# Expert stage of a graph-and-mixture layer: where the combining diagonals are built, and how a token's expert rows lie in memory

## The chip, the cores and the metric

One core of one Trainium2 chip runs the whole program. The metric is the device time of one execution in microseconds (us). The profile is one execution taken by the hardware profiler; its span goes from its first instruction to its last.

## The reference, cut to what matters

Input is x, 3125 tokens of 256 numbers. A graph part (two rounds of x @ W, a weighted sum over 50,000 edges, a layer norm) gives new rows x1. A mixture part follows; for each token of the normalised x1:

```python
gate_logits = x @ gate_w + gate_b                  # 16 experts
topk_vals, topk_idx = jax.lax.top_k(gate_logits, 2)
topk_w = jax.nn.softmax(topk_vals, axis=-1)
h = relu(x @ w1[e] + b1[e]); expert_out = h @ w2[e] + b2[e]
moe = sum over the two chosen experts of topk_w * expert_out
y = x + moe
out = x1 + ((y - mean(y)) / sqrt(var(y) + eps) * gamma + beta)
```

The change touches only the last two steps: the weighted sum of a token's two expert rows, and the way these rows travel.

## The kernel before, in words

The tokens are 25 tiles of up to 128 (`NT = 25`, `P = 128`); the last tile has `LAST = 53` tokens. Tile t, partition p is token 128 t + p.

**Graph part** (`gnn`). Most of the time goes here. Near its end it scatters, for each chosen pair of token and expert, two numbers into a table `home` (L718 to L725): the token's row, and the row in the DRAM tensor `planes` (in the profile `expert_rows_by_token`) to which the expert's result has to go. Both come from the tile `pair`, which GpSimd fills with iotas (L692, L693). Before the change, token 128 t + p of plane k has row k * 3200 + 128 t + p.

**Expert blocks** (`experts`, up to L2025). A block is 128 slots of one expert. For blocks 8 to 57 the engines do this, each in its own hand-written order:
- SyncE loads the block's two columns of `home` into `ids` (L1758). GpSimd gathers the token rows (L1704) and, five blocks later, scatters 128 result rows of 1 KB into `planes` (L204).
- TensorE turns the rows (L231), multiplies by w1 (L1792, 16 matmuls) and by w2 (L1805, 8 matmuls).
- ScalarE, in `next_block`, copies the next block's w1 into `w1s` (L1874), then the turned rows out of PSUM (L1880).
- VectorE applies bias and relu (L1967), adds row and bias (L1982) and the product (L1990), and behind block 14 computes the two gate weights `top_w` and raises `gate_set` (L2013 to L2015).

When the blocks are over, ScalarE builds the **diagonals** (L1908 to L1915): for tile t and plane k a 128 x 128 matrix with the gate weights of the tile's tokens on its diagonal, `ident * top_w`. There are `DIAGS = 12` tile slots, two matrices in each; the first 4 lie in `w1e`, the other 8 in the weight buffers `w1s`, and so wait for the last block's first product. GpSimd at that time sends the last rows and waits for their landing (L1728 to L1731), then reads a register and branches (L1733). The end of this instruction block (L1689) is a barrier of all engines.

**Combining** (`combine`).
- SyncE fetches the planes into SBUF in `GROUPS = (1, 2, 3, 4, 5, 5, 5)` tiles, plane 0 and plane 1 in turn (L2058 to L2065). The tile's 128 rows go to 128 partitions. In the last group the four full tiles are one DMA, and the 53 rows of tile 24 another (L2065). Then the same queue stores each finished tile (L2068).
- TensorE waits for a tile's group and sums the planes with two products with the diagonals (L2082); the last group counts as landed when all four of its DMAs have (L2077).
- VectorE computes mean and variance and subtracts and scales (L2115 to L2125), ScalarE the root and the scaling (L2090, L2100), and between them the diagonals of tiles 12 to 24, as slots come free (L2091 to L2096). GpSimd adds x1 (L2106). A last barrier (L2055) ends the program.

Of the kernel before, what the change touches and what calls it, by code (L numbers as in the profile page):

```python
# [24 lines left out]
ACT = mybir.ActivationFunctionType  # L25
AX_X = mybir.AxisListType.X

P = 128
# [4 lines left out]
NT = -(-N // P)  # L33
LAST = N - (NT - 1) * P
# [47 lines left out]

BANKS, BANK = 8, 512
GROUPS = (1, 2, 3, 4, 5, 5, 5)
XRING, DIAGS, OWN_DIAGS = 3, 12, 4
BLOCKS = (2 * N + EXPERTS * (P - 1)) // P
REGION = NT * P
EARLY, EARLY_IN, BY_ACT, EARLY_T = 8, 4, 6, 19
# [5 lines left out]
FIXED = 4  # L94
# [162 lines left out]
def gnn(nc, sem, g):  # L257
    x, src, dst, edge_weight = g["x"], g["src"], g["dst"], g["edge_weight"]
    ident, ones, below, eps = g["ident"], g["ones"], g["below"], g["eps"]
# [4 lines left out]
    w1e, b1e, b2e, xb, ids, zeros = (g[n] for n in ("w1e", "b1e", "b2e", "xb", "ids", "zeros"))  # L264
# [14 lines left out]
    with ExitStack() as ctx:  # L279
# [31 lines left out]
        lent = g["hidt"][:, :, :, :].rearrange("p s c q -> p (s c q)")  # L311
# [57 lines left out]
        at = PARTS * D + 3 * P + 1  # L369
# [6 lines left out]
        base = sb("base", [P, EXPERTS])  # L376
# [22 lines left out]
        pair = sb("pair", [P, 2, NT, 2], I32)  # L399
# [40 lines left out]
        routing = sem("routing")  # L440
# [32 lines left out]
        with nc.Block(no_gpsimd_drain=True) as block:  # L473
# [117 lines left out]
            def _(pool):  # L591
# [6 lines left out]
                                   base=0, pattern=[[-1, SH]], channel_multiplier=1).then_inc(picked_dst, 1)  # L598
                pool.affine_select(out=ident[:, :], in_=ident[:, :], compare_op=ALU.not_equal, fill=1.0,
                                   base=0, pattern=[[-1, P]], channel_multiplier=1).then_inc(consts, 1)  # L600
                pool.wait_ge(picked_dst, 1)
                pool.affine_select(out=pick[:, :], in_=pick[:, :], compare_op=ALU.not_equal, fill=4096.0,
                                   base=-SH, pattern=[[-1, SH]], channel_multiplier=1).then_inc(consts, 1)
# [12 lines left out]
                                   base=1 - CH, pattern=[[-CH, P // CH]], channel_multiplier=1).then_inc(late_consts, 1)  # L616

                pool.affine_select(out=below[:, :], in_=below[:, :], compare_op=ALU.is_gt, fill=0.0,
                                   base=0, pattern=[[1, P]], channel_multiplier=-1).then_inc(late_consts, 1)
# [70 lines left out]

                for k in range(2):
                    pool.iota(pair[:, k, :, 0], pattern=[[-P, NT]], base=(NT - 1) * P, channel_multiplier=1).then_inc(routing, 1)  # L692
                    pool.iota(pair[:, k, :, 1], pattern=[[P, NT]], base=k * REGION, channel_multiplier=1).then_inc(routing, 1)  # L693
                pool.iota(eids[:, :], pattern=[[1, EXPERTS]], base=0, channel_multiplier=0,
                          allow_small_or_imprecise_dtypes=True).then_inc(routing, 1)
                pool.iota(base[:, :], pattern=[[REGION, EXPERTS]], base=0, channel_multiplier=0,
# [13 lines left out]
                                   pattern=[[0, 1]], channel_multiplier=-1).then_inc(routing, 1)  # L710
# [913 lines left out]
def experts(nc, sem, g):  # L1624
    used = g["used"]
    ident, top_w, w_off, row_tile, totals, best, eg = (g[n] for n in ("ident", "top_w", "w_off", "row_tile", "totals", "best", "eg"))
    w_in, load_up, load_down = g["w_in"], g["load_up"], g["load_down"]
    gamma, gate_set = g["gamma"], sem("gate_set")
    x2_dram, home, planes = g["x2_dram"], g["home"], g["planes"]
# [3 lines left out]
    usual = BLOCKS - RARE  # L1633
    assert usual % 2 == 0 and usual > FIXED + ring and EARLY % 2 == 0
    USUAL, ALL = usual + EARLY, BLOCKS + EARLY
    w1e, b1e, b2e, xb, hidt, yb, ids = (g[n] for n in ("w1e", "b1e", "b2e", "xb", "hidt", "yb", "ids"))
    xt, taken, early_f, early_n, early_e = (g[n] for n in ("xt_e", "taken", "early_f", "early_n", "early_e"))
    ids_in, xb_in, y_out = g["ids_in"], g["xb_in"], g["y_out"]
    x_turned, xt_ready, h_ps, hidt_ready, out_ps, y_taken, y_ready = (
        g[n] for n in ("x_turned", "xt_ready", "h_ps", "hidt_ready", "out_ps", "y_taken", "y_ready"))  # L1640
# [9 lines left out]
    with ExitStack() as ctx:  # L1650
# [3 lines left out]
        with ExitStack() as inner:  # L1654
# [17 lines left out]
            one_on = sbi("one_on", [P, DYN])  # L1672
            gap = sbi("gap", [P, NT])
            early_skip = sbi("early_skip", [P, DYN])
            own_diag = w1e[:, :].rearrange("p (t k q) -> p t k q", k=2, q=P)
            gam = sbi("gam", [P, D])
            gb_in, diag_ready = sem("gb_in"), sem("diag_ready")
            lent = w1s[:, :, :, :].rearrange("p s c f -> p (s c f)").rearrange("p (t k q) -> p t k q", k=2, q=P)

            def diag(t, k):  # L1680
                at = t % DIAGS
                return own_diag[:, at, k, :] if at < OWN_DIAGS else lent[:, at - OWN_DIAGS, k, :]


            b_in, b2_in, b2_rest, counts, tv, table_ready, gap_ready, exp_ready = (
# [3 lines left out]
            with nc.Block(no_gpsimd_drain=True) as block:  # L1689
# [160 lines left out]
                @block.scalar  # L1850
                def _(act):
                    act.dma_start(b1r[TURN * KF:EXPERTS * KF, :], g["eb1"][0:EXPERTS - TURN].rearrange("e (c p) -> (e c) p", p=P)).then_inc(b_in, 16)
                    act.dma_start(b1r[0:TURN * KF, :], g["eb1"][EXPERTS - TURN:EXPERTS].rearrange("e (c p) -> (e c) p", p=P)).then_inc(b_in, 16)
                    early_xt(act, 4, px[0])
                    early_y(act, 2, py[0])
                    early_xt(act, 5, px[1])
                    early_relu(act, 4, ph[0])
                    early_y(act, 3, py[0])
                    early_xt(act, 6, px[0])
                    early_relu(act, 5, ph[1])  # L1860
                    early_y(act, 4, py[0])
                    early_xt(act, 7, px[1])
                    act.wait_ge(b1_ps, 1)
                    act.activation(b1t[:, :], pb, ACT.Copy).then_inc(b1_ready, 1)
                    act.wait_ge(ids_in[EARLY % IDS], 32)
                    load_b2(act, 0, FIXED, b2_in)
                    act.dma_start(gam[:, :], gamma.rearrange("(a d) -> a d", a=1).to_broadcast([P, D])).then_inc(gb_in, 16)
                    early_y(act, 5, py[1])
                    regs = [act.alloc_register(f"expert_a{k}") for k in range(2)]

                    def stage(k):

                        e = act.snap(regs[k], min_val=0, max_val=EXPERTS - 1)
                        act.activation(w1s[:, k, :, :].rearrange("p c f -> p (c f)"), w1[:, bass.ds(e * (KD * F), KD * F)],  # L1874
                                       ACT.Copy).then_inc(w1_ready, 1)

                    def copy_x(b, s):

                        act.wait_ge(x_turned, b + 1)
                        act.activation(xt[:, s, :, :].rearrange("p c q -> p (c q)"), px[s], ACT.Copy).then_inc(xt_ready, 1)  # L1880

                    def next_block(b):
                        late = b - EARLY
                        if late == FIXED:
                            act.wait_ge(table_ready, 1)
                            for k in range(EXPERTS // WGROUP):
                                act.wait_ge(w_in[k], 32 * WGROUP)
                        if late >= FIXED:
                            act.reg_load(regs[b % 2:b % 2 + 1], w_off[0:1, late - FIXED:late - FIXED + 1])
                        act.wait_ge(h_ps, b - 1)  # L1890
                        if late >= FIXED:
                            stage(b % 2)
                        copy_x(b, b % 2)

                    for b in range(EARLY, USUAL + 2):
                        next_block(b)
                        if b == EARLY + 1:
                            load_b2(act, FIXED, EXPERTS - TURN, b2_rest)
                            load_b2(act, EXPERTS - TURN, EXPERTS, b2_rest)
                        if b == EARLY + 2:  # L1900
                            act.wait_ge(gap_ready, 1)
                            act.activation(eg[:, :], gap[:, :], ACT.Exp).then_inc(exp_ready, 1)
                    with act.If(more(act, "act")):
                        for b in range(USUAL + 2, ALL):
                            next_block(b)
                        act.wait_ge(h_ps, ALL)
                        act.wait_ge(w1_ready, BLOCKS - FIXED)
                    act.wait_ge(gate_set, 1)  # L1908
                    for t in range(DIAGS):
                        if t == OWN_DIAGS:  # L1910
                            act.wait_ge(h_ps, USUAL + 1)
                            act.wait_ge(w1_ready, usual + 2 - FIXED)
                        for k in range(2):
                            ins = act.activation(diag(t, k), ident[:, :], ACT.Copy, scale=top_w[:, k, t:t + 1])
                        ins.then_inc(diag_ready, 1)  # L1915

                @block.vector
                def _(dve):
# [109 lines left out]
def combine(nc, sem, g, sb, diag, gam, gb_in, diag_ready):  # L2028
# [26 lines left out]
    with nc.Block() as block:  # L2055
        @block.sync
        def _(sp):
            for c, (at, n) in enumerate(zip(begins, GROUPS)):  # L2058
                full = n if at + n < NT else n - 1
                for k in range(2):  # L2060
                    r = k * REGION + at * P
                    sp.dma_start(ya[:, k, at:at + full, :],  # L2062
                                 planes[r:r + full * P, :].rearrange("(n p) d -> p n d", p=P)).then_inc(fetched[c], 16)
                    if full < n:
                        sp.dma_start(ya[0:LAST, k, NT - 1, :], planes[r + full * P:r + full * P + LAST, :]).then_inc(fetched[c], 16)  # L2065
            for d in range(NT):
                sp.wait_ge(done, d + 1)
                sp.dma_start(out[d * P:d * P + rows(d), :], res[0:rows(d), d, :]).then_inc(stored, 16)  # L2068
            sp.wait_ge(stored, 16 * NT)
# [80 lines left out]
```

## Time and profile before

| | us |
|---|---|
| median of 3 runs | 1179.08 (1175.92 to 1179.27) |
| the profiled execution's own time | 1175.62 |
| its span | 1173.9 |
| graph part and expert blocks, up to the barrier | 0 to 1130.2 |
| combining, up to the last add | 1130.2 to 1164.6 |

A profile view gives, for an instruction or a group, where it starts, how long it runs, how long its engine was idle just before and what ended that idle time. "SPq" is SyncE's queue, on which it issues DMAs; "PEld" is TensorE's loading of weights. A clock of 1.00 is 2.4 GHz, 0.50 is 1.2 GHz. "DMA share" is the mean busy share of the core's 16 DMA queues.

### The profile page before, as it was taken

The numbers are of one execution on the slowest core, as the hardware profiler recorded it, in microseconds if no ns is written. First come the engines' busy times: TensorE is split into PE (matmuls) and PEld (weight loads), VectorE is DVE, ScalarE is ACT, GpSimd is POOL, SyncE is SP. The second block draws the span as 40 slices with busy tenths as digits, with TensorE's granted clock in tenths as the row PEclk, the third lists the DMA queues.
The fourth block names the chain that finished last, engine by engine and source line by source line (L and its number), as shares of the span: only waits on it lengthen the run. The fifth ranks groups of instructions, "written<-read, shape, count | busy, mean of one in ns | idle before, by whom it ended". The sixth has DMA issues, their size and how long they took to land. (4 is left out here: it accounts for less than half of the span.)

```text
span 1173.9 us, 19637 instructions
## 1 busy us (share of the span) xinstructions
PE 1076.2 (92%) x6397; PEld 932.1 (79%) x6397; DVE 713.3 (61%) x2156; ACT 395.7 (34%) x930; POOL 617.2 (53%) x676
## 2 busy tenths in 40 slices
PE   3787889999999999699999999999998999999964
PEld 2666768888888888588787788888877899999953
DVE  8999991135444444325367777777777655545435
ACT  3758765312222222112222222222213243333365
POOL 5777777777777777771002221221126855555524
PEclk9975558999999999899999999999999999999988
DMA  6999940243443331322075444545457632222255
GB/s 224 311 382 377 361 170 2 80 153 113 134 148 113 118 108 57 113 75 95 8 289 185 156 170 166 167 169 175 148 152 258 190 117 73 73 70 73 73 163 182
DMA packets 81200, 181.56 MB, mean 155 GB/s; under 512 B 29617, under 2 KB 59142, under 8 KB 75078
## 3 DMA queue, kind: packets, MB, share of 16 engines
q1 hardware_dynamic: 49736, 152.34, 36.6%
q0 software_dynamic: 19776, 15.76, 5.4%
q10 hardware_dynamic: 11582, 12.14, 3.3%
q8 instruction: 55, 0.90, 0.3%
q14 instruction: 51, 0.42, 0.1%
HBM read 122.77 MB, written 57.41 MB: 153 GB/s over the span
## 5 line engine op out<-in xcount | busy, mean ns | idle before, releaser
L650 POOL DMA_INDIRECT weights_by_cell<-hidt x391 | 392.0, 1003 | 132.5 <-issue 123.0
L1590 PE MATMUL ps<-x_rows,w 128*128 128x256 f32 x1250 | 284.8, 382 | 9.0 <-DMA w<-weights_by_cell 9.0
L1590 PE MATMUL ps<-w 128*128 128x256 f32 x1164 | 268.9, 383 | 0.0
L1590 PEld LDWEIGHTS ps<-x_rows,w 128*128 128x128 f32 x1250 | 235.6, 192 | 40.6 <-DMA w<-weights_by_cell 9.8
L1590 PEld LDWEIGHTS ps<-w 128*128 128x128 f32 x1164 | 214.6, 191 | 25.7
L716 POOL TENSOR_TENSOR x_rows<-hot,beta_b 128x256 f32<-128x256 f32 x25 | 18.1, 723 | 279.3 <-DVE hot L1030 279.3
L204 POOL DMA_INDIRECT expert_rows_by_token<-yb,ids x58 | 57.6, 994 | 78.0 <-DVE yb L1990 75.5
L1967 DVE TENSOR_SCALAR hidt<-ps,b1t 128x128 f32<-128x128 f32 x200 | 56.3, 344 | 67.4 <-PE ps L1792 67.4
L1805 PE MATMUL ps<-w,hidt 128*128 (+1 forms) x400 | 94.6, 379 | 0.0
L1792 PEld LDWEIGHTS ps<-xt_e,w1s 128*128 128x128 f32 x752 | 91.4, 192 | 2.4
L1792 PE MATMUL ps<-xt_e,w1s 128*128 128x128 f32 x752 | 91.5, 275 | 0.0
L1338 PE MATMUL ps<-xt_e,pick 128*128 128x256 f16 x196 | 58.9, 406 | 34.7 <-DVE layer L887 34.2
L1805 PEld LDWEIGHTS ps<-w,hidt 128*128 128x128 f32 x400 | 72.1, 190 | 7.7
L991 DVE TENSOR_TENSOR layer<-ps,layer 128x256 f32<-128x256 f32 x52 | 22.1, 426 | 86.2 <-ACT layer L1234 85.4
L1480 PE MATMUL ps<-layer 128*128 128x256 bf16 x444 | 57.6, 274 | 8.3 <-issue 8.2
L1374 PE MATMUL ps<-w,hot 128*128 128x75 bf16 x400 | 64.7, 319 | 0.0
L1704 POOL DMA_INDIRECT xb<-normalised_rows,ids x54 | 52.7, 976 | 16.5 <-PE ps L231 13.3
L1480 PEld LDWEIGHTS ps<-layer 128*128 128x128 bf16 x444 | 42.0, 98 | 24.1 <-issue 15.9
L1880 ACT ACTIVATE xt_e<-ps 128x256 f32<-128x256 f32 x52 | 20.0, 384 | 117.1 <-PE ps L231 117.1
L723 POOL DMA_INDIRECT token_and_home_of_slot<-pair,slot_id x50 | 50.2, 1004 | 11.9 <-issue 11.1
L1011 DVE COPY_PREDICATED layer<-mark_a,zeros 128x256 f32<-128x256 int32 x50 | 22.5, 450 | 55.7 <-ACT mark_a L1251 54.9
L1338 PEld LDWEIGHTS ps<-xt_e,pick 128*128 128x128 f16 x196 | 16.5, 117 | 49.0 <-DVE layer L887 39.0
(293 smaller groups left out, 1679.1 us busy)
## 6 DMA issues: line engine op xcount, KB each, us to landing
w<-weights_by_cell SPq DMA_DIRECT2D x46, 1600.0 KB
weights_by_cell<-w SPq DMA_DIRECT2D x26, 1600.0 KB, 8.7
w<-in_L_ffn_w_dram SPq DMA_DIRECT2D x32, 512.0 KB, 10.2
weights_by_cell<-hidt POOLq DMA_INDIRECT x391
normalised_rows<-hot ACTq DMA_DIRECT2D x25, 128.0 KB, 6.3
w<-in_x_dram ACTq DMA_DIRECT2D x1, 3072.0 KB
hot<-in_x_dram ACTq DMA_DIRECT2D x24, 128.0 KB, 7.7
out_dram<-w SPq DMA_DIRECT2D x24, 128.0 KB
```

The costliest lines, as they stand in the source:

```text
L204: pool.indirect_dma_start(planes[:, :], bass.IndirectOffsetOnAxis(ap=ids[:, j % IDS, 1:2].bitcast(U32), axis=0), yb[:, j % 2, :], None).th ...
L650: pool.indirect_dma_start(adj[:, :], bass.IndirectOffsetOnAxis(ap=cell[0:m, c:c + 1].bitcast(U32), axis=0), w_cell[0:m, n, half * CH + j:h ...
L723: pool.indirect_dma_start(home[:, :], bass.IndirectOffsetOnAxis(ap=slot_id[0:m, k, d:d + 1].bitcast(U32), axis=0), pair[0:m, k, d, :], Non ...
L1011: link(dve.copy_predicated(y, mark_a[:, 0:D].bitcast(I32), zeros[:, 0:D]))
L1338: mm = pe.matmul(bank(at, k * SBE, (k + 1) * SBE), pick[:, j:j + 1].to_broadcast([P, P]), key_part[:, g, :], start=True, stop=True)
L1374: mm = pe.matmul(bank(6, 0, 3 * NT), hot[:, i % DRING, :, k], hot_w[:, i % DRING, :, :, k].rearrange("p a b -> p (a b)"), start=(i == 0 an ...
L1480: mm = pe.matmul(bank(2 + i % 3, 0, D), fold_bits[:, k % 2, cols], ov_parts[:, k % 2, c, :], start=begins and c == 0, stop=ends and c == P ...
L1590: mm = pe.matmul(ov_bank(k), ring[:, place_of(k), s * P:(s + 1) * P], tab[q][:, s, :], start=(s == 0), stop=(s == NT - 1))
L1704: pool.indirect_dma_start(xb[:, b % ring, :], None, x2_dram[0:(EARLY_T if b < EARLY else NT) * P, :], bass.IndirectOffsetOnAxis(ap=ids[:, ...
L1792: mm = pe.matmul(ph[s][:, f * P:(f + 1) * P], w, xt[:, s, c, :], start=(c == 0), stop=(c == KD - 1))
L1805: mm = pe.matmul(py[s], hidt[:, s, c, :], w, start=(c == 0), stop=(c == KF - 1))
L1967: ins = dve.tensor_scalar(hidt[:, s, c, :], ph[s][:, c * P:(c + 1) * P], bias, 0.0, ALU.add, ALU.max)
```

## The change

It builds the diagonals of tiles 0 to 8 during the expert blocks: ScalarE makes one tile's pair behind `next_block` of blocks 18 to 26. Slots 0 to 3 are in `w1e` as before, 4 and 5 in `zeros`, 6 to 8 in a new tile `more_diag`. Diagonals 9 to 11 are made after the blocks, in `w1s`. And the planes get another order of rows: token 128 t + p has row k * 3200 + 25 p + t, so that one partition's tiles are neighbours in DRAM. The fetches follow. The last group is now cut by partitions: its rows 0 to 52 with five tiles are one DMA, its rows 53 to 127 with four tiles the other.

```diff
-XRING, DIAGS, OWN_DIAGS = 3, 12, 4
+XRING, DIAGS, OWN_DIAGS, DIAGS_FROM = 3, 12, 9, 18
...
                 for k in range(2):
                     pool.iota(pair[:, k, :, 0], pattern=[[-P, NT]], base=(NT - 1) * P, channel_multiplier=1).then_inc(routing, 1)
-                    pool.iota(pair[:, k, :, 1], pattern=[[P, NT]], base=k * REGION, channel_multiplier=1).then_inc(routing, 1)
+                    pool.iota(pair[:, k, :, 1], pattern=[[1, NT]], base=k * REGION, channel_multiplier=NT).then_inc(routing, 1)
...
-            own_diag = w1e[:, :].rearrange("p (t k q) -> p t k q", k=2, q=P)
+            own_diag = [(a, t) for a, n in ((w1e[:, :].rearrange("p (t k q) -> p t k q", k=2, q=P), 4),
+                                            (g["zeros"][:, :].rearrange("p (t k q) -> p t k q", k=2, q=P), 2),
+                                            (sbi("more_diag", [P, OWN_DIAGS - 6, 2, P]), OWN_DIAGS - 6)) for t in range(n)]
...
+                    def make_diag(t):
+                        for k in range(2):
+                            ins = act.activation(diag(t, k), ident[:, :], ACT.Copy, scale=top_w[:, k, t:t + 1])
+                        ins.then_inc(diag_ready, 1)
+
                     for b in range(EARLY, USUAL + 2):
                         next_block(b)
+                        if b == DIAGS_FROM:
+                            act.wait_ge(gate_set, 1)
+                        if 0 <= b - DIAGS_FROM < OWN_DIAGS:
+                            make_diag(b - DIAGS_FROM)
...
-                    act.wait_ge(gate_set, 1)
-                    for t in range(DIAGS):
-                        if t == OWN_DIAGS:
-                            act.wait_ge(h_ps, USUAL + 1)
-                            act.wait_ge(w1_ready, usual + 2 - FIXED)
-                        for k in range(2):
-                            ins = act.activation(diag(t, k), ident[:, :], ACT.Copy, scale=top_w[:, k, t:t + 1])
-                        ins.then_inc(diag_ready, 1)
+                    act.wait_ge(h_ps, USUAL + 1)
+                    act.wait_ge(w1_ready, usual + 2 - FIXED)
+                    for t in range(OWN_DIAGS, DIAGS):
+                        make_diag(t)
...
                 for k in range(2):
-                    r = k * REGION + at * P
-                    sp.dma_start(ya[:, k, at:at + full, :],
-                                 planes[r:r + full * P, :].rearrange("(n p) d -> p n d", p=P)).then_inc(fetched[c], 16)
-                    if full < n:
-                        sp.dma_start(ya[0:LAST, k, NT - 1, :], planes[r + full * P:r + full * P + LAST, :]).then_inc(fetched[c], 16)
+                    rows_of = planes[k * REGION:(k + 1) * REGION, :].rearrange("(p n) d -> p n d", n=NT)
+                    if full == n:
+                        sp.dma_start(ya[:, k, at:at + n, :], rows_of[:, at:at + n, :]).then_inc(fetched[c], 16)
+                    else:
+                        sp.dma_start(ya[0:LAST, k, at:at + n, :], rows_of[0:LAST, at:at + n, :]).then_inc(fetched[c], 16)
+                        sp.dma_start(ya[LAST:P, k, at:at + full, :], rows_of[LAST:P, at:at + full, :]).then_inc(fetched[c], 16)
```

## Rows read from the trace of the kernel before

**Rows 1.** The page, parts 1 and 2: engines' busy time, DMA packets by size.

```profile
PE 1076.2 (92%) x6397; PEld 932.1 (79%) x6397; DVE 713.3 (61%) x2156; ACT 395.7 (34%) x930; POOL 617.2 (53%) x676
...
DMA packets 81200, 181.56 MB, mean 155 GB/s; under 512 B 29617, under 2 KB 59142, under 8 KB 75078
```

**Rows 2.** The chain that ended last, in time order: start, us, what.

```profile
1145.29 10.12 DMA w<-expert_rows_by_token
...
1163.88 0.68 POOLq L2055
```

**Rows 3.** Timeline of the last blocks and the barrier: start, us, engine, line [idle before].

```profile
1122.79 2.45 ACT L1914 ACTIVATE w1e<-ident,top_w 128x128 f32<-128x128 f32 x8 [0.48 <-issue]
...
1124.43 0.97 POOL L204 DMA_INDIRECT expert_rows_by_token<-yb,ids  x1 [2.77 <-DVE yb L1990]
1125.15 4.76 ACT L1914 ACTIVATE w1s<-ident,top_w 128x128 f32<-128x128 f32 x16
...
1130.25 12.38 SPq L2062 DMA_DIRECT2D w<-expert_rows_by_token  x13
```

**Rows 4.** The line L204 alone, 1120 to 1124.3 us: the scatter's landing.

```profile
DMA to landing us min/median/max: 4.0/4.0/4.0
```

**Rows 5.** DMA issues of the whole span: KB each, median us to landing.

```profile
token_and_home_of_slot<-w SPq DMA_DIRECT2D x1, 472.0 KB, 10.6
...
w<-expert_rows_by_token SPq DMA_DIRECT2D x2, 128.0 KB, 2.1
...
w<-expert_rows_by_token SPq DMA_DIRECT2D x2, 53.0 KB
```

**Rows 6.** Stretches: us, busy by engine, clock, DMA share, GB/s.

```profile
1138.00:1148.00 10.00, 9.66 (x42) 7.88 (x43) 9.27 (x41) 9.15 (x31) 6.01 (x9) 1.00 1.09 351
...
151.00:157.00 6.00, 5.19 (x64) 3.85 (x63) 5.88 (x18) 3.79 (x10) 4.58 (x5) 0.50 1.02 422
```

**Rows 7.** SyncE's own waits, 1110 us to the end: total, times, longest.

```profile
SPq L2055 <- DMA out_dram<-w: 3.8, 1, 3.8
```

**Rows 8.** Timeline of SyncE, the last store.

```profile
1164.59 0.25 SPq L2068 DMA_DIRECT2D out_dram<-w  x1
```

**Rows 9.** Timeline of an expert block, ScalarE and TensorE.

```profile
1107.43 1.06 ACT L1874 ACTIVATE w1s<-w 128x1024 f32 x1
...
1108.53 1.95 PE L1792 MATMUL ps<-xt_e,w1s 128*128 128x128 f32 x16
...
1110.73 0.38 ACT L1880 ACTIVATE xt_e<-ps 128x256 f32<-128x256 f32 x1 [2.25 <-PE ps L231]
...
1112.26 1.95 PE L1792 MATMUL ps<-xt_e,w1s 128*128 128x128 f32 x16
```

**Rows 10.** Timeline of combining: its first tiles, and the last group.

```profile
1132.86 4.74 PE L2082 MATMUL ps<-w,w1e 128*128 128x256 f32 x12 [9.24 <-DMA w<-expert_rows_by_token]
...
1135.05 0.43 DVE L2115 BATCH_NORM_STATS2 stats<-ps 128x6 f32<-128x256 f32 x1 [10.89 <-PE ps L2082]
...
1136.75 0.43 DVE L2115 BATCH_NORM_STATS2 stats<-ps 128x6 f32<-128x256 f32 x1 [1.06 <-PE ps L2082]
...
1137.69 0.42 DVE L2115 BATCH_NORM_STATS2 stats<-ps 128x6 f32<-128x256 f32 x1
...
1155.46 3.72 PE L2082 MATMUL ps<-w,w1s 128*128 128x256 f32 x16 [1.67 <-DMA w<-expert_rows_by_token]
...
1156.62 0.43 DVE L2115 BATCH_NORM_STATS2 stats<-ps 128x6 f32<-128x256 f32 x1 [1.24 <-PE ps L2082]
...
1158.48 0.42 DVE L2115 BATCH_NORM_STATS2 stats<-ps 128x6 f32<-128x256 f32 x1
...
1161.02 0.43 DVE L2115 BATCH_NORM_STATS2 stats<-ps 128x6 f32<-128x256 f32 x1 [0.61 <-PE ps L2082]
...
1162.48 2.08 POOL L2106 TENSOR_TENSOR w<-w,x_rows 128x256 f32<-128x256 f32 x3 [0.86 <-ACT w L2100]
```

**Rows 11.** Stretches around the idle time before combining: the clock is third from the end.

```profile
1122.00:1123.00 1.00, 1.00 (x6) 0.90 (x5) 0.00 (x0) 0.52 (x2) 0.00 (x0) 1.00 0.42 139
...
1127.00:1128.00 1.00, 0.00 (x0) 0.00 (x0) 0.00 (x0) 1.00 (x4) 0.00 (x0) 0.50 0.05 12
```

More of the change, by code:

```diff
@@ L1681, in diag @@
                 at = t % DIAGS
-                return own_diag[:, at, k, :] if at < OWN_DIAGS else lent[:, at - OWN_DIAGS, k, :]
+                if at < OWN_DIAGS:
+                    a, j = own_diag[at]
+                    return a[:, j, k, :]
+                return lent[:, at - OWN_DIAGS, k, :]
             b_in, b2_in, b2_rest, counts, tv, table_ready, gap_ready, exp_ready = (
```

## The prediction

> **What bounds the kernel now.** The page first: TensorE is busy for 92% of the span [rows 1], but that is the graph part and the expert blocks, which the change hardly touches. The chain of waits tells of the end. It runs from the barrier through SyncE's issues into one DMA of `expert_rows_by_token`, 10.12 us from issue to landing, and from there through the last five tiles to GpSimd's last add at about 1164.6 [rows 2, 10]; some 9.3 us of closing barrier follow. So combining ends when the last group of tiles has landed, at 1155.4, plus a tail of 9.2 us. VectorE needs 0.93 us a tile (two tiles from 1156.62 to 1158.48) and was nearly through with tile 19 by then: TensorE had been idle for 1.67 us, VectorE for 1.24 [rows 10]. The fetch is late by little. The question is what the change does to this one landing.
>
> **Why it lands when it does.** The stretch 1138 to 1148 has nothing but 1 KB packets of this fetch: 351 GB/s at a full DMA share, 21.9 GB/s on each of 16 queues [rows 6]. The full tiles are 24 x 128 KB x 2 = 6144 KB, or 384 KB a queue. Spread evenly, the two 53 KB pieces would add 7 KB: 391 KB x 1.024 / 21.9 = 18.3 us. If instead both pieces of 53 rows go through one queue, that one has 490 KB: 22.9 us. SyncE's first issue is at 1130.25 [rows 3]. A 128 KB fetch lands 2.1 us after its issue [rows 5], of which 8 KB a queue are 0.4; so some 1.7 us are latency. Even spread gives 1130.25 + 1.7 + 18.3 = 1150.3, one queue 1154.9; seen is 1155.4. The last store, 53 rows too, says the same: issued at 1164.59, waited for until 3.8 us behind its issue's end, 1168.6 [rows 7, 8]. On one queue 53 KB take 2.5 us and 1.7 of latency, 4.2 together, giving 1168.8; spread they would give 1166.4. I conclude that a DMA over 53 partitions runs on a single queue, and that this queue set the landing. What the fetch has beyond its bytes is then 25.2 - 22.9 = 2.3 us.
>
> **The change, part by part.**
>
> (a) Long packets. The builder joins what is contiguous on both sides: the table of homes, written by a DMA of the same form (p, r, c), is 472 KB or 60,416 pairs of 8 bytes, and the whole program has 29,617 packets under 512 B [rows 1, 5]. So I expect one packet of n KB per partition. Its price: 1 KB takes 1.024/21.9 = 47 ns; 12.5 KB, as the cell reads of 151 to 157 us have at 422 GB/s, 26.4 a queue, take 485 ns [rows 6]. A line through both gives 8.6 ns + 38 ns per KB: 85, 123, 161 and 199 ns for 2 to 5 KB. The bounds are the two rows: nothing gained, or all at 26.4.
>
> (b) The last group, cut by partitions. This is where I expect the loss. Rows 0 to 52 now carry all five tiles: 265 KB a plane instead of 53, and over 53 partitions still. The single queue gets, for groups 0 to 5, 8 packets per plane and group: 16 x (47 + 85 + 123 + 161 + 199 + 199) ns = 13.0 us; for the pieces of 53 rows 106 packets of 5 KB: 21.1 us; and its part of the pieces of 75 rows. No row shows 75 partitions. If they spread as 128 do, it is about 5 packets of 4 KB a plane, 1.6 us; if they too go alone, 150 packets, 24.2 us. I take the even spread: the rows fit equal shares (128 over 16 queues, 53 is prime), and 75 is 15 x 5. Sum 35.7 us against 22.9: **+12.8 us** (41.6 and +18.7 if the packets stay at 1 KB; 34.5 and +11.6 if all went at 26.4). The Trainium skill, page "DMA: Bandwidth & Descriptors", section "Why a DMA increments its semaphore by 16 and not by 1", says that a transfer uses the largest number of queues up to 16 that divides its slowest dimension: by it 53 is one queue and 75 is fifteen. The trace agrees for 53; no run here shows 75 yet.
>
> (c) Diagonals among the blocks. Two activations cost about 0.6 us (24 take 7.2 us) [rows 3]. ScalarE is idle for 2.25 us in each block, and the weight copy that they push back, from 1107.43 to 1108.49, is for the product at 1112.26: 3.2 us of slack after 0.6 is taken [rows 9]. TensorE sets the block's pace. The wait for `gate_set` at block 18 is on something raised behind block 14. Cost nothing; if the cover were gone, 9 x 0.6 = 5.4 us, and below nothing is no room, since no engine waits less.
>
> (d) Behind the blocks. 18 of 24 activations go, 5.4 us of ScalarE, and it ends at about 1124.6 instead of 1129.9. Late next is GpSimd: its last scatter is issued at 1124.43 and lands 4.0 us later, 1128.4 [rows 3, 4]; then a register and a branch, for which ScalarE's same step took 0.48. So the barrier comes at 1128.9 instead of 1129.9: **-1.0 us** (0 to -1.5).
>
> (e) The tail. After block work stopped, the clock went from 1.00 to 0.50 (1.2 GHz) within five microseconds [rows 11]. Now TensorE waits over 13 us for the last group (tile 19 is over at about 1153), so I expect it at 0.50 again. At that clock the first tile took 2.19 us from its matmul to the statistics against 1.16 in the last group, and the third came 4.83 after the start against 3.02 [rows 10]. The last tile hangs on the third (2.54 us). **+1.8 us** (0 to 1.8).
>
> (f) Stores. They queue behind the late pieces. At the landing some 20 tiles of 8 KB wait on that queue, 7.5 us of work, beside a tail of 11: hidden. SyncE may stand in its issues for long, but nothing else waits for it. The scatter writes as many rows of 1 KB to other places, and the iota has the same size: nothing.
>
> Sum: 12.8 - 1.0 + 1.8 = **+13.6 us**. The profiled execution's 1175.62 becomes 1189.2. The median shown is 3.5 above that execution, so on its level it is 1192.7; I give **1192.5**. What a measurement of this kernel can tell from no change is about 0.3%, 3.5 us.
>
> **The rivals.**
> 1. Faster: the pieces of 53 rows do spread, and what was late before was queueing behind the stores that SyncE issues from 1147. Then nothing holds the last group (some 18 us in all), VectorE's 0.93 us a tile decides: tile 2's statistics come 7.44 us after the first issue, 22 more tiles 20.5, so tile 24's are at 1129.25 + 27.9 = 1157.2 instead of 1161.02: -3.8 us, 1175.3 and just faster. It decides as soon as the pieces have four queues or more. For it: only landings, not queues, can be seen. Against: two separate landings fit one queue within 0.5 us. The Trainium skill's page "DMA: Bandwidth & Descriptors", "Rules for kernel authors", says that two transfers to disjoint partition halves both spray over all 16 engines; read for this cut it would give this rival's 1175.3. The trace speaks against it. Chance 0.09, of which 0.05 is faster and 0.04 (spread over a few queues, or a little less gain) no difference.
> 2. The layout doesn't do what it says: packets stay at 1 KB. 890 KB at 21.9 are 41.6 us, so +18.7 - 1.0 + 1.8 = +19.5: 1198.6. Chance 0.10.
> 3. The pieces of 75 rows are alone on a queue too: +22.6 more, 1215. Chance 0.03.
> 4. The forecast: 0.78.
>
> **How the numbers follow.** The range takes the forecast's bounds (+11.6 - 1.5 + 0 = +10.1 to +12.8 + 1.8 = +14.6), counted from either level of the runs, 1185.7 to 1193.7, and rival 2: 1185 to 1200. Slower is 0.78 + 0.10 + 0.03 = 0.91.
>
> **What would show it.** Right: packets of 2 KB to 8 KB in the fetch; the first fetch near 1129; a wait of TensorE on `expert_rows_by_token` of over 10 us ahead of tile 20; the chain through that DMA; from about 1146 a DMA share near one sixteenth plus stores; the last group landing near 1167; clock 0.50 at its first matmul. Wrong: the last group landing before 1152 (rival 1), a wait after 1171 (rival 2), TensorE's gaps growing in blocks 18 to 26 (part c).

## The result and the profile after

| | before | after |
|---|---|---|
| median | 1179.17 us (1175.92 to 1180.58) | 1193.85 us (1190.24 to 1199.15) |
| the profiled execution's own time | 1175.62 | 1192.98 |
| its span | 1173.9 | 1191.2 |

The ratio is 1.0118 (95% interval 1.0094 to 1.0141): slower by 13.9 us on the level of 1179 (11.1 to 16.6 by the interval), where the forecast was +13.6 and 1192.5. The spans of the two profiled executions are 17.3 us apart. The profiles show where these 17.3 us lie.

The end of the blocks and the barrier after the change, in the timeline (start, us, engine, line); compare [rows 3]:

```profile
1124.15 1.86 ACT L1902 ACTIVATE w1s<-ident,top_w 128x128 f32<-128x128 f32 x6 [0.25 <-issue]
...
1126.03 0.97 POOL L204 DMA_INDIRECT expert_rows_by_token<-yb,ids  x1 [2.77 <-DVE yb L2000]
...
1129.75 7.40 SPq L2073 DMA_DIRECT2D w<-expert_rows_by_token  x12
```

ScalarE is through at 1126.0, GpSimd's last scatter is issued at 1126.03, and the first fetch follows 3.72 us later; it was 5.82 before. The scatter itself comes 1.6 us later than before. The blocks are not the cause, since the 54 gathers of one line take 193.1 us from first to last start, and took 193.0 (917.8 to 1110.8). In the view of that line (duration min/median/max, first and last start):

```profile
L1709 POOL DMA_INDIRECT xb<-normalised_rows,ids x54: 972/973/1177, 919.3 to 1112.4; - x54
```

All but 0.1 of the 1.6 us are already there at the first of them, so they come from before it, where the change alters only the numbers that one iota writes. It is a difference between executions: e3 below, whose graph part is that of before, has its last scatter 2.7 us later than the profile of before.

The diagonals made in the blocks, by the slots they go to, from the view of line L1902:

```profile
L1902 ACT ACTIVATE w1e<-ident,top_w x8: 388/390/392, 970.8 to 982.3; 128x128 f32<-128x128 f32 x8
L1902 ACT ACTIVATE more_diag<-ident,top_w x6: 388/392/392, 993.2 to 1001.0; 128x128 f32<-128x128 f32 x6
```

Then the fetch. The chain that ended last:

```profile
1142.12 28.06 DMA w<-expert_rows_by_token
...
1181.16 0.68 POOLq L2065
```

It runs through one DMA as before [rows 2], but 28.06 us long instead of 10.12. The last group lands at 1170.2, **40.4 us** after the first issue instead of 25.2. What the queues did meanwhile is in the stretches (us, busy by engine, clock, DMA share, GB/s):

```profile
1133.75:1137.75 4.00, 4.00 (x10) 2.72 (x10) 1.41 (x6) 0.70 (x3) 0.00 (x0) 0.50 0.90 289
...
1140.00:1144.00 4.00, 4.00 (x20) 3.48 (x19) 4.00 (x17) 3.66 (x13) 2.31 (x4) 1.00 1.02 421
1149.00:1153.00 4.00, 4.00 (x21) 3.51 (x20) 4.00 (x18) 4.00 (x15) 2.98 (x5) 1.00 0.07 30
...
1166.00:1167.00 1.00, 0.00 (x0) 0.00 (x0) 0.00 (x0) 0.00 (x0) 0.00 (x0) 0.50 0.06 26
```

The third and fourth rows are the finding of this case. A DMA share of 0.06 to 0.07 is one queue of sixteen, and 26 GB/s is what one queue moves with 5 KB packets. Fifteen queues have nothing of the fetch to do, and in the last row all five engines stand still too. The packets have become long: in the stretch 1140 to 1144 they are 370, of which all but 39 are between 2 KB and 8 KB. The 39 have 4 bytes each and mark that a queue has done its part of a DMA:

```profile
DMA packets 370, 1.68 MB, mean 421 GB/s; under 512 B 39, under 2 KB 39, under 8 KB 370
```

These marks show the queues themselves. They arrive on the semaphore of a group of tiles. Two DMAs over 128 partitions leave 32 there, and a DMA that uses fewer than 16 queues adds one more 0.1 to 0.2 us behind the end of its issue. Without those, the last group leaves 34 marks in the kernel before, which is 2 x (16 + 1), and 32 in the changed kernel, 2 x (1 + 15): the 53 rows went through one queue, the 75 rows through fifteen. The same count comes out for e6 and e7 below. From 1158.51 to 1168.92 the trace has 53 packets of 5 KB one behind the other, one every 196 ns, and right behind them five of 4 KB, one every 161 ns: a fifteenth of 75.

The last tiles in the timeline, against [rows 10]:

```profile
1170.23 2.07 PE L2093 MATMUL ps<-w,more_diag 128*128 128x256 f32 x4 [16.46 <-DMA w<-expert_rows_by_token]
...
1172.34 0.43 DVE L2126 BATCH_NORM_STATS2 stats<-ps 128x6 f32<-128x256 f32 x1 [16.55 <-PE ps L2093]
...
1174.05 0.43 DVE L2126 BATCH_NORM_STATS2 stats<-ps 128x6 f32<-128x256 f32 x1 [0.69 <-PE ps L2093]
1175.75 0.43 DVE L2126 BATCH_NORM_STATS2 stats<-ps 128x6 f32<-128x256 f32 x1 [0.69 <-PE ps L2093]
...
1178.30 0.43 DVE L2126 BATCH_NORM_STATS2 stats<-ps 128x6 f32<-128x256 f32 x1 [0.42 <-PE ps L2093]
...
1179.76 2.08 POOL L2117 TENSOR_TENSOR w<-w,x_rows 128x256 f32<-128x256 f32 x3 [0.72 <-ACT w L2111]
```

TensorE stood for 16.46 us where it had stood for 1.67. From its first product the last tile's statistics are 8.07 us away (5.56 before), and from the landing to the last add it is 11.7 us (9.2 before). So the 17.3 us of the two spans are: graph part +1.6, barrier -2.1, landing +15.3, tail +2.5.

### The profile page after: what moved, and what is told of

It reads as the page before. It is cut to its first block and busy times, and to the rows that moved or that the text cites. A ratio compares the mean times of both kernels' runs of the same rounds, so it can differ in the third digit from the quotient of the medians.

```text
span 1191.2 us, 19637 instructions
## 1 busy us (share of the span) xinstructions
PE 1080.2 (91%) x6397; PEld 934.7 (78%) x6397; DVE 713.4 (60%) x2156; ACT 394.2 (33%) x930; POOL 618.4 (52%) x676
## 5 line engine op out<-in xcount | busy, mean ns | idle before, releaser
L1590 PEld LDWEIGHTS ps<-x_rows,w 128*128 128x128 f32 x1250 | 236.2, 192 | 41.8 <-DMA w<-weights_by_cell 10.7
L204 POOL DMA_INDIRECT expert_rows_by_token<-yb,ids x58 | 57.7, 994 | 77.9 <-DVE yb L2000 75.3
L1709 POOL DMA_INDIRECT xb<-normalised_rows,ids x54 | 52.8, 978 | 16.6 <-PE ps L231 13.4
L723 POOL DMA_INDIRECT token_and_home_of_slot<-pair,slot_id x50 | 50.2, 1003 | 11.9 <-issue 11.1
L1172 ACT ACTIVATE ht<-ps 128x256 f32<-128x256 f32 x50 | 19.2, 384 | 108.5 <-PE ps L1390 108.5
```

Of the source, the lines that this page charges most:

```text
L204: pool.indirect_dma_start(planes[:, :], bass.IndirectOffsetOnAxis(ap=ids[:, j % IDS, 1:2].bitcast(U32), axis=0), yb[:, j % 2, :], None).th ...
L723: pool.indirect_dma_start(home[:, :], bass.IndirectOffsetOnAxis(ap=slot_id[0:m, k, d:d + 1].bitcast(U32), axis=0), pair[0:m, k, d, :], Non ...
L1590: mm = pe.matmul(ov_bank(k), ring[:, place_of(k), s * P:(s + 1) * P], tab[q][:, s, :], start=(s == 0), stop=(s == NT - 1))
L1709: pool.indirect_dma_start(xb[:, b % ring, :], None, x2_dram[0:(EARLY_T if b < EARLY else NT) * P, :], bass.IndirectOffsetOnAxis(ap=ids[:, ...
```

## The experiments

Every kernel ran beside the kernel before. "Landing" is the time from the first fetch's issue to the last group's arrival.

**e1, e2: the new order of rows, another cut.** e1 cuts the last group by tiles again, e2 does not cut it at all.

```diff
# e1_cut_by_tiles, against after
-                    if full == n:
...
+                    sp.dma_start(ya[:, k, at:at + full, :], rows_of[:, at:at + full, :]).then_inc(fetched[c], 16)
+                    if full < n:
+                        sp.dma_start(ya[0:LAST, k, NT - 1:NT, :], rows_of[0:LAST, NT - 1:NT, :]).then_inc(fetched[c], 16)
# e2_all_128, against after (the first edit, in the experts' block on SyncE, makes the rest of tile 24 defined; SyncE and VectorE wait for it)
+                    for k in range(2):
+                        sp.dma_start(planes[k * REGION:(k + 1) * REGION, :].rearrange("(p n) d -> p n d", n=NT)[LAST:P, NT - 1, :], g["x1_rows"][LAST:P, 0, :]).then_inc(gb_in, 16)
...
+                    sp.dma_start(ya[:, k, at:at + n, :], rows_of[:, at:at + n, :]).then_inc(fetched[c], 16)
```

> The changed kernel, with the last group cut by tiles again: four tiles over 128 partitions, tile 24 alone over 53. Rows of planes stay at 25 p + t. One-queue theory: the queue that carries the 53-partition pieces loses 2 x 53 x 4 KB and gets 106 packets of 1 KB; from the first fetch's issue to the last group's landing it takes 18.6 us (as groups 0 to 5 took in the changed kernel) + 2.6 + 5.0 = 26 us instead of 40.4, and TensorE's clock does not fall, so the span is near 1191.2 - 14 - 2.5 = 1174.5 us. Rival (the new order of rows, not the cut, makes the fetch slow): the landing stays at about 40 us and the span near 1191.

> The changed kernel, with the last group as one DMA of five tiles over 128 partitions in each plane; the 75 rows of tile 24 that no token has are written once before the expert blocks (two DMAs of 75 KB), so that what is fetched is defined. One-queue theory: no transfer is left that uses one queue; the last group lands about 22 us after the first issue, VectorE's 0.93 us a tile decides, tile 24's statistics come some 29 us after the first issue and the span is near 1172 us, the fastest of all. Rival (slow order of rows): near 1191.

Measured: e1 1177.13 us against 1180.25 for before, ratio 0.9975 (0.9959 to 0.999), span 1174.2; e2 1177.77, ratio 0.9971 (0.9956 to 0.9986), span 1179.2 (its last scatter was issued at 1130.2, 5.8 us later than in the profile of before, so graph part and blocks were slow in that execution). In e1's timeline the last group's landing:

```profile
1131.76 7.99 SPq L2072 DMA_DIRECT2D w<-expert_rows_by_token  x13
...
1155.36 1.13 PE L2091 MATMUL ps<-w,more_diag 128*128 128x256 f32 x4 [0.40 <-DMA w<-expert_rows_by_token]
```

That is 23.6 us where 26 were expected and the rival had 40. In e2 TensorE does not wait for the last group at all; the view of the fetch line gives 13.0 us from the last issue, at 1143.8, to its landing, 21.1 us behind the first (22 expected):

```profile
L2075 SPq DMA_DIRECT2D w<-expert_rows_by_token x14: 337/439/1498, 1135.7 to 1143.8; - x14
...
DMA to landing us min/median/max: 2.1/7.5/13.0
```

The new order of rows is not what costs. With another cut there is a small gain over the kernel before, 0.25 to 0.3% in these two; how much of it is due to the order is open, since of the kernels below with the old order e4 gains nothing and e3, uncut, 0.2%.

**e3: the old order, uncut.** Does one queue set the landing before the change too?

```diff
# e3_old_order_all_128, against before (the rest of tile 24 made defined as in e2)
-                    sp.dma_start(ya[:, k, at:at + full, :],
-                                 planes[r:r + full * P, :].rearrange("(n p) d -> p n d", p=P)).then_inc(fetched[c], 16)
-                    if full < n:
...
+                    sp.dma_start(ya[:, k, at:at + n, :],
+                                 planes[r:r + n * P, :].rearrange("(n p) d -> p n d", p=P)).then_inc(fetched[c], 16)
```

> The kernel before, with its old order of rows and its old place of the diagonals, but the last group as one DMA of five tiles over 128 partitions (the 75 rows without a token written beforehand). One-queue theory: 400 KB a queue instead of 490 on one, so the last group lands 21 us after the first issue instead of 25.2, TensorE does not wait for it, and the span falls by 2.9 us to about 1171. Rival (the stores behind the fetches, not one queue, made the kernel before land at 25.2): landing and span unchanged, 1173.9.

Measured: 1177.63 against 1180.25, ratio 0.9979 (0.9962 to 0.9996). The span is 1175.6, not the expected 1171, but its blocks ended 2.7 us later than in the profile of before. By its semaphore the last group landed at 1155.21, 22.3 us behind the first issue, 2.8 us sooner than before. From the first issue (1132.88) to tile 24's statistics (1162.74) it is 29.9 us, before 30.8 (1130.25 to 1161.02), and TensorE waits for the fetch once only, at the very first tile:

```profile
PE ps L2083 <- DMA w<-expert_rows_by_token: 9.5, 1, 9.5
```

So the wait for the last group was one for a single queue before as well, and the stores, which this kernel has too, did not make it. Removing it was worth 0.9 us, not the expected 2.9: the landing came forward by 2.8 us, the statistics of tile 24 only by 0.9. That VectorE's own pace sets them then is the likely reason, not shown.

**e4, e5: each half of the change alone.**

```diff
# e5_layout_only, against before (with it the fetches of after); e4_diagonals_only takes the same edit back, against after
-                    pool.iota(pair[:, k, :, 1], pattern=[[P, NT]], base=k * REGION, channel_multiplier=1).then_inc(routing, 1)
+                    pool.iota(pair[:, k, :, 1], pattern=[[1, NT]], base=k * REGION, channel_multiplier=NT).then_inc(routing, 1)
```

> The changed kernel with the old order of rows and the old fetches: only the diagonals are moved. My theory: the blocks keep their pace (240.8 us from the first gather to the last scatter), the barrier comes 1.0 us earlier against the last scatter's issue, or 2.1 if GpSimd's last landing is as quick as in the changed kernel, the last group lands 25 us after the first issue, and the span is 1 to 2 us below 1173.9. Rival (the added activations slow the blocks, or the barrier waits for GpSimd anyway): same or longer.

> The kernel before with the new order of rows and the new fetches, cut at partition 53, and the diagonals where they were. One-queue theory: the whole loss is here: 40 us from the first issue to the last landing, TensorE's clock at half at that point, a span 1 to 2 us above the changed kernel's 1191.2, near 1193. Rival (moving the diagonals costs part of the loss): clearly below 1191.

Measured: e4 1179.84 against 1180.25, ratio 1.0005 (0.9989 to 1.002), span 1173.4; e5 1195.44 against 1181.93, ratio 1.0115 (1.0086 to 1.0144), span 1191.9. e4 and e5 in the timeline:

```profile
1124.89 0.97 POOL L204 DMA_INDIRECT expert_rows_by_token<-yb,ids  x1 [2.76 <-DVE yb L2000]
1129.31 11.27 SPq L2072 DMA_DIRECT2D w<-expert_rows_by_token  x12
...
1154.92 1.13 PE L2092 MATMUL ps<-w,more_diag 128*128 128x256 f32 x4 [1.33 <-DMA w<-expert_rows_by_token]
```

```profile
1125.72 0.97 POOL L204 DMA_INDIRECT expert_rows_by_token<-yb,ids  x1 [2.76 <-DVE yb L1990]
1131.53 6.70 SPq L2063 DMA_DIRECT2D w<-expert_rows_by_token  x12
...
1171.22 6.05 PE L2083 MATMUL ps<-w,w1s 128*128 128x256 f32 x16 [16.45 <-DMA w<-expert_rows_by_token]
```

The whole loss is in the layout half: landing 39.6 us, wait 16.45. With the diagonals alone the first fetch follows 4.42 us behind the last scatter, not 5.82 as before, but the expected 1 to 2 us did not show in the median: no gain that the runs can tell from none.

**e6, e12: the 53 partitions as 48 and 5.** The smallest edit by which the suspected rule of equal shares can be told from "few partitions, one queue".

```diff
# e6_cut_48_53 and e12_cut_48_again, against after; TensorE waits for 96
-                        sp.dma_start(ya[0:LAST, k, at:at + n, :], rows_of[0:LAST, at:at + n, :]).then_inc(fetched[c], 16)
-                        sp.dma_start(ya[LAST:P, k, at:at + full, :], rows_of[LAST:P, at:at + full, :]).then_inc(fetched[c], 16)
+                        for lo, hi, m in ((0, 48, n), (48, LAST, n), (LAST, P, full)):
+                            sp.dma_start(ya[lo:hi, k, at:at + m, :], rows_of[lo:hi, at:at + m, :]).then_inc(fetched[c], 16)
```

> The changed kernel, but the 53 partitions of the last group in two DMAs: 0 to 47 and 48 to 52, each with five tiles; 53 to 127 as before. If queues are used by equal shares (48 over 16, 5 over 5, 75 over 15), the fullest queue carries in the last group 2 x (3 + 1) x 5 KB + 2 x 5 x 4 KB = 18 packets, 3.2 us, and the last group lands about 22 us after the first issue, span near 1172. If any DMA over fewer than 64 partitions goes to one queue: 96 + 10 packets of 5 KB still, 40 us, near 1191.

> The kernel with the cut at 48 and 53 once more, beside the others and the kernel before on one chip, for its ratio to the kernel before: the first three rounds gave 0.9944, the kernel with all 128 partitions 0.9971, and by the profiles both should gain the same, about 3 to 4 us (0.997).

Measured: e6 1176.38 against 1181.93, ratio 0.9944 (0.9925 to 0.9963); e12 1177.61 against 1179.69, ratio 0.9983 (0.9965 to 1.0). Spans 1175.4 and 1174.8, where 1172 was expected (the last scatter came 2.5 and 2.3 us later than in the profile of before). TensorE has no wait at tile 20 in either; in e6 tile 24's statistics come 29.95 us after the first issue (40.4 us was only the landing in the changed kernel):

```profile
1132.61 6.68 SPq L2073 DMA_DIRECT2D w<-expert_rows_by_token  x12
...
1162.56 0.43 DVE L2126 BATCH_NORM_STATS2 stats<-ps 128x6 f32<-128x256 f32 x1 [0.68 <-PE ps L2093]
```

Cutting 53 into 48 and 5 takes away the loss. The last group's semaphore in e6 has 72 marks, 2 x (16 + 5 + 15): 48 partitions went through sixteen queues, 5 through five, 75 through fifteen. The two ratios, from different rounds, lie apart by more than their intervals, so a gain of about 0.2 to 0.5% over the kernel before is all that can be said.

**e7: twice the suspected cost.**

```diff
# e7_cut_126, against after; TensorE waits for 96
+                        for lo, hi, m in ((0, LAST, n), (LAST, 126, full), (126, P, full)):
+                            sp.dma_start(ya[lo:hi, k, at:at + m, :], rows_of[lo:hi, at:at + m, :]).then_inc(fetched[c], 16)
```

> The changed kernel, but the 75 partitions of the last group in two DMAs: 53 to 125 (73 partitions, a prime number) and 126 to 127. It doubles the suspected cost: by the one-queue theory 146 packets of 4 KB at 161 ns are added to the same queue, 23.5 us, less the 1.6 that its share of the 75 was: the last group lands about 62 us after the first issue and the span is near 1213 us. If only the piece of 53 is special, 40 us and 1191.

Measured: 1216.01 us in one run, span 1214.3 where 1213 was forecast. Landing 60.3 us (1133.07 to 1193.34):

```profile
1133.07 6.68 SPq L2073 DMA_DIRECT2D w<-expert_rows_by_token  x12
...
1142.79 36.53 SPq L2076 DMA_DIRECT2D w<-expert_rows_by_token  x4
...
1193.34 2.07 PE L2093 MATMUL ps<-w,more_diag 128*128 128x256 f32 x4 [37.04 <-DMA w<-expert_rows_by_token]
```

Two partitions fewer in one DMA, 73 instead of 75, cost 20 us. The last group has 8 marks, 2 x (1 + 1 + 2), and from 1160 to 1170 the DMA share is 0.06 at 26 GB/s. It also bears out that 75 partitions were spread in the changed kernel.

**e8, e9: the tail.** Does the clock or the stores' traffic lengthen it? Filler products, whose result is overwritten, stand ahead of the wait for the last group: 120 in e8, 32 in e9.

```diff
# e8_clock_kept (120) and e9_clock_kept_32 (32), against after
+                    if t >= BANKS:
+                        pe.wait_ge(y_used, t - BANKS + 1)
+                    if c == len(GROUPS) - 1:
+                        for j in range(32):
+                            pe.matmul(y_of(t), ident[:, :], g["w2"][:, (NT + TMPS) * D:(NT + TMPS + 1) * D],
+                                      start=True, stop=True)
...
```

> The changed kernel, with 120 matmuls 128x128x256 into the PSUM bank of tile 20 ahead of TensorE's wait for the last group (their result is overwritten). It separates the tail from the landing: if the 11.7 us from the landing to the last add (9.2 in the kernel before) are longer because the clock is at 0.50 after 16 us without work, the clock is at 1.00 at the landing if the filler lasts long enough, and the tail is 9.2 us; 120 fillers of two passes at about 0.24 us each last some 29 us at full clock and may run 10 us past the landing, so the tail is read from the first product of tile 20 on. Rival (stores slow the tail): still 11.7.

> The run with 120 fillers showed that one filler takes 0.48 us, so that they outlasted the landing by 34 us and the stores were over by then: that run could not tell the clock from the stores. Now 32 fillers, 15.3 us, begun when TensorE is through with tile 19, some 24 us after the first issue: they end about 1 us before or after the landing (40.4 us), with the stores still queued. Clock theory: the clock is 1.00 at the landing, the tail from landing to last add is 9.2 to 10 us instead of 11.7, and the span about 2 us below the changed kernel's. Stores theory: tail 11.7 as before.

Measured: e8 1226.74 us in one run (span 1224.7). The fillers lasted 52 us, to 1206.35, when the stores that were under way at the landing were over, so that e8 alone cannot tell clock from stores. e9: 1193.37 against 1179.69, ratio 1.0121 (1.0095 to 1.0148), no gain in the median; span 1191.3. From the first product of tile 20 to tile 24's statistics it is 5.46 us in e8 (1206.35 to 1211.81), 7.13 in e9 (1171.35 to 1178.48), 8.07 in the changed kernel and 5.56 before. A filler took 0.44 us in e9, not the expected 0.48; they ended at 1168.3, and the clock fell just as the wait was over. The stretches of e9:

```profile
1168.00:1171.00 3.00, 0.26 (x2) 0.00 (x0) 0.00 (x0) 0.00 (x0) 0.00 (x0) 1.00 0.59 203
1171.00:1172.00 1.00, 0.65 (x2) 0.57 (x3) 0.00 (x0) 0.00 (x0) 0.00 (x0) 0.79 0.81 275
1172.00:1174.00 2.00, 2.00 (x6) 1.53 (x6) 0.73 (x4) 0.05 (x1) 0.00 (x0) 0.50 0.72 246
1174.00:1176.00 2.00, 2.00 (x9) 1.68 (x8) 1.31 (x6) 1.28 (x5) 0.73 (x1) 0.75 0.07 24
```

With the clock low for two tiles instead of three, the tail is one step shorter, 10.7 us. And in the kernel before, the same tiles had full clock and the stores' traffic together, and took 0.93 us each, as in e8 without that traffic:

```profile
1156.00:1158.00 2.00, 2.00 (x11) 1.71 (x9) 1.38 (x6) 0.94 (x4) 0.90 (x2) 1.00 0.80 272
```

In the changed kernel tiles 21 and 22 took 1.70 us each at 0.50 (1.2 GHz), with less traffic (101 and 74 GB/s in the stretches 1172 to 1174 and 1174 to 1176). The clock lengthens the tail, not the stores; that keeping it high shortens the median was not shown.

**e10: packets of 5 KB from the start.**

```diff
# e10_five_groups, against e6_cut_48_53
-GROUPS = (1, 2, 3, 4, 5, 5, 5)
+GROUPS = (5, 5, 5, 5, 5)
```

> The kernel with the cut at 48 and 53, with GROUPS = (5, 5, 5, 5, 5): every packet of the fetch is 5 KB (4 KB in the last piece) from the first on. In all runs the fetch moved only 260 to 310 GB/s from 4 to 7 us after its first issue, while 2, 3 and 4 KB packets were under way in the new order and 1 KB packets in the old. If small packets are slow, the stretch from 3 to 7 us after the first issue now runs at over 400 GB/s. If it is a start-up effect whatever the packet, it is again below 330 there. VectorE starts later, since five tiles must land before tile 0: 2 to 3 us, so the span is some 2 us above the other's.

Measured: 1175.37 us in one run, span 1173.6. Its first issue is at 1128.34; the stretch from 3.7 us behind it:

```profile
1132.00:1136.00 4.00, 2.12 (x5) 1.76 (x6) 0.00 (x0) 0.00 (x0) 0.00 (x0) 0.50 1.02 417
```

417 GB/s, where the changed kernel had 289 from 4 to 8 us behind its first issue (first row of the stretches above). So the queues are not slow merely because a fetch has just begun (one execution). Whether the size of the packets or the number of small DMAs makes the slow stretch stays open: both changed here.

**e11: the clock kept up ahead of the first tile.**

```diff
# e11_cut_48_clock, against e6_cut_48_53; behind the last block, and again 6 times ahead of tile 0
+                    pe.wait_ge(xt_ready, USUAL + 2)
+                    for j in range(7):
+                        pe.matmul(px[0], ident[:, :], xb[:, 0, :], start=True, stop=True)
```

> The kernel with the cut at 48 and 53, with 7 filler matmuls of TensorE behind the last block (beside GpSimd's last landing) and 6 more behind the barrier, ahead of tile 0. Clock theory: the clock stays at 1.00 through the first tiles, tile 2's statistics come 6 us after the first issue instead of 7.3 to 9.5, and the span is 1 to 1.5 us shorter. Rival: the first tiles wait for their landings anyway and nothing is gained.

Measured: 1175.58 against 1179.69, ratio 0.9959 (0.9944 to 0.9975), span 1175.8. Tile 2's statistics come 7.1 us after the first issue (8.5 in e12, 7.3 in e6), not 6. The clock was 1.00 up to 1138, but TensorE waited 0.80 us for tile 1's rows, as the rival had it, and in the stretch 1142 to 1145 the clock was down to 0.55. The median is the lowest of those timed in rounds side by side (e9: 1193.37, e12: 1177.61), but its interval overlaps e12's, so that the fillers are what makes it so is not shown. It beats both kernels.

## Why the prediction was right

- **One queue for 53 partitions (b).** Right, the step that carries the sum. Shown by the share of 0.06 at 26 GB/s, by the marks on the last group's semaphore, by e7 (doubled), e6 (removed by cutting 53 into 48 and 5) and e5 (the loss without the diagonals). The prediction's remark that only landings and not queues can be seen is wrong: the trace has these marks. The Trainium skill, "DMA: Bandwidth & Descriptors", section "Why a DMA increments its semaphore by 16 and not by 1", has the rule that the number of queues is the largest up to 16 that divides the slowest dimension; the marks agree with it for 53 and 73 (one queue), 75 (fifteen), 48 (sixteen), 5 (five) and 2 (two). The rival drawn from its "Rules for kernel authors", that disjoint partition halves both spread over all queues, does not hold for this cut: of its two parts, the one of 53 partitions used one queue and the one of 75 fifteen.
- **The size of that term (a).** +12.8 forecast, +15.3 seen. The last group took 21.9 us of it (22.7 forecast), since group 5's last landing is at 1148.3: the last issue of these twelve, 1136.5, and the longest landing, 11.8, in the view of their line:

```profile
L2073 SPq DMA_DIRECT2D w<-expert_rows_by_token x12: 336/432/1223, 1129.8 to 1136.5; - x12
...
DMA to landing us min/median/max: 2.1/6.7/11.8
```

  That is 18.6 us behind the first issue, against 15.3 by my line through 1 KB and 12.5 KB packets (13.0, and 2.3 beyond the bytes). The line holds where packets follow each other: 196 and 161 ns for 5 and 4 KB, where it gives 199 and 161. It failed for the small groups at the start: what moved from 1131.75 to 1137.75, at 292 GB/s, would have taken 4.5 us by the line and took 6.0. The rest of the 3.3 us was not isolated; the marks of group 5 are spread from 1144.2 to 1148.3, though every queue had the same bytes, and the landing is the last of them. This is the mis-sized term: 3.3 us too little, partly met by 0.8 too much in the last group.
- **Diagonals among the blocks (c).** Right: 193.1 us against 193.0.
- **The barrier (d).** -1.0 forecast, -2.1 in this profile. The time from the last scatter's issue to the first fetch was 5.8 in the three kernels where ScalarE sets it (before, e3, e5): its last diagonal ends at 5.5. In the eleven with the diagonals moved it lay between 3.6 (e11) and 5.7 (e6, e7), 4.8 in the mean: -1.0 on average, and in some runs almost nothing. GpSimd's last landing decides there: the last mark of the scatter comes 2.4 to 4.5 us behind its issue, and the first fetch 1.2 us behind that mark in all eleven. The forecast had 4.0 for the landing and 0.8 from there to its first fetch at 1129.25; the means are 3.6 and 1.2, so that its -1.0 is right by two errors that cancel.
- **The tail (e).** +1.8 forecast, +2.5 seen. The mechanism is as forecast, but three tiles and not two were made at half clock: the third tile's statistics come 5.52 us behind the first product, where the forecast took 4.83.
- **Stores (f).** Hidden, as forecast, though SyncE stood for 11.21 us in one issue and the first store went out at 1153.37 instead of 1147.25.
- **Rivals.** 1 (the pieces spread), 2 (packets stay at 1 KB) and 3 (75 partitions on one queue) are out by the 0.06 share, the packet sizes, the marks and e7.
- **How near the number came.** Partly luck. Without the graph part the terms of the two profiles add up to 15.7 us, not 13.6: landing and tail cost 3.2 us more than forecast, and the barrier happened to give 1.1 more in this execution. The 13.9 us of the medians are known only to 11.1 to 16.6, so that they come within 0.3 of the forecast says little.

## What to carry to other kernels

Ask of every DMA how many partitions it has before how many bytes: 53 or 73 of them used one queue of sixteen here, 26 GB/s, and the same 53 cut into 48 and 5 used sixteen and five. In a chain of fetches the fullest queue sets the last group's landing, so count kilobytes per queue, not per DMA. And when a wait ahead of TensorE grows from 2 to 16 us, as here, count the first tiles behind it at half clock.

## What the runs showed of the hardware that was not expected

- The last scatter's landing varies: its last mark came 2.4 to 4.5 us behind its issue, and the first fetch 3.6 to 5.7 us behind it, over eleven executions with the same or nearly the same code there. Moving the diagonals off that barrier gained anything between 2 us and nearly nothing.
- The first microseconds of the fetch are slow with growing groups (289 GB/s with packets of 2 to 4 KB) and were not with 5 KB from the first (417 GB/s, one execution).
- Behind much work on a single queue the issuing engine stands: one issue took 11.21 us here, for the last four of which one queue alone was at work (the stretch 1149 to 1153 above). In e6, where no queue had much more than the others, the longest issue of the fetch took 1.02 us. That the queue has no room for more is the likely reason, not shown:

```profile
1142.12 11.21 SPq L2076 DMA_DIRECT2D w<-expert_rows_by_token  x1
1153.37 28.74 SPq L2079 DMA_DIRECT2D out_dram<-w  x25
```
